# Expert rows: scattered whole into one region per expert, tiles loaded by plain DMA; shared down products moved behind the next item's gate and up products

### What does this kernel compute?

```python
def _L1_ffn_ref(hidden_states, router_w, bias, gate_w, up_w, down_w, sh_gate_w, sh_up_w, sh_down_w):
    x = hidden_states.reshape(-1, D)
    topk_idx, tw = _route(x, router_w, bias)      # 4 of 16 experts for each token, and their weights
    combine = (jax.nn.one_hot(topk_idx, E, dtype=tw.dtype) * tw[..., None]).sum(1)
    h = jnp.einsum('td,edf->etf', x, gate_w)
    u = jnp.einsum('td,edf->etf', x, up_w)
    y = jnp.einsum('etf,efd->etd', jax.nn.silu(h) * u, down_w)
    routed = jnp.einsum('etd,te->td', y, combine)
    sh = jax.nn.silu(x @ sh_gate_w) * (x @ sh_up_w) @ sh_down_w
    return (routed + sh).reshape(hidden_states.shape)
```

### Which lines change?

The normed row, the token number and the 16 routing weights now stand together in one row of 288 numbers of `xm`. GpSimd scatters that whole row (1,152 bytes) for each choice into `rows_dram`, which has a region of 4,224 rows for every expert. SyncE writes 128 padding rows behind the end of each region, and then loads the tiles of stage D with plain DMAs of 128 consecutive rows, eight tiles ahead at most. The small records, their gather and their transposes are gone; so are the store of `xm` and GpSimd's gather of each tile. The token number for the indirect add and the weight come out of the loaded tile, for the weight by two small VectorE instructions per tile. In `B_STEPS` the shared down products have a lag of 8 items, where it was 7, and ScalarE and VectorE follow.

```diff
+ROW = 288
+ID, ROUTE = DIM, DIM + 1
+REGION = TOKENS + P
+XG = 8
+assert ROUTE + EXPERTS <= ROW
 FS = 512
 KS = FS // P
 H = 2
 ITEMS = TILES // H
 B_PER = 4
 B_TURNS = ITEMS // B_PER
-WORK = 10752
+WORK = 10752 + 128
...
-        xm_dram = dram("xm_dram", (TOKENS + PAD_ROWS, DIM))
-
-
-        recs_dram = dram("recs_dram", ((EXPERTS * BLOCKS + 1) * P, 2))
+
+
+        rows_dram = dram("rows_dram", (EXPERTS * REGION + P, ROW))
...
-        xm = in_work_b.take([P, 2, H, DIM])
+        xm = in_work_b.take([P, 2, H, ROW])
...
         in_fc2 = Shelf(fc2_w[:].rearrange("p k n -> p (k n)"))
-        xg = in_fc2.take([P, G, DIM])
         xgT = in_fc2.take([P, G, KD, P])
+        in_work_d = Shelf(work[:, SLOT_TILES * EXPERTS:])
+        xg = in_work_d.take([P, XG, ROW])
...
-        B_STEPS = [("fc1", 1), ("xxT", 2), ("gu", SHARED_LAG), ("o", 3), ("count", 4), ("down", SHARED_LAG),
+        B_STEPS = [("fc1", 1), ("xxT", 2), ("gu", SHARED_LAG), ("down", SHARED_LAG + 1), ("o", 3), ("count", 4),
                    ("v", 2), ("u", 2), ("fc2", 1),
...
+            def end_regions(g, j):
+
+                if isinstance(g, int) and item(g, j) == ITEMS - 1:
+                    sp.wait_ge(zeros_stored, 48)
+                    sp.wait_ge(ends_known, 1)
+                    for n in range(EXPERTS):
+                        end = sp.value_load(end_rows[0:1, n:n + 1], min_val=0, max_val=EXPERTS * REGION - P)
+                        sp.dma_start(rows_dram[bass.ds(end, P), :], pad_rows[:]).then_inc(pads_in, 16)
+
+            def load_rows(t):
+                row = sp.value_load(tile_rows[t % P:t % P + 1, t // P:t // P + 1], min_val=0, max_val=EXPERTS * REGION)
+                sp.dma_start(xg[:, t % XG, :], rows_dram[bass.ds(row, P), :]).then_inc(rows_loaded[t % XG], 16)
+
+            def first_rows(g, j):
+
+                if isinstance(g, int) and item(g, j) == ITEMS - 1:
+                    sp.wait_ge(rows_known, 1)
+                    for k in range(2):
+                        sp.wait_ge(h3_stored[k], 16 * ITEMS + 16)
+                        sp.wait_ge(rows_scattered[k], ITEMS // 2 * (16 * TOP * H))
+                    sp.wait_ge(b_read["xmT"], ITEMS)
+                    sp.wait_ge(pads_in, 16 * EXPERTS)
+                    for t in range(XG):
+                        load_rows(t)
+
+            pipeline(sp, B_TURNS, B_PER, [(load_h1, 0), (load_experts, 0), (store_shared, SHARED_LAG + 2), (store_h3, 4),
+                                          (load_down, 4), (end_regions, 5), (first_rows, 6)], peel=3)
 
             for j in range(2):
                 sp.wait_ge(h3_stored[j], 16 * ITEMS + 16)
                 sp.wait_ge(sh_stored[j], 16 * ITEMS + 16)
-                sp.wait_ge(xm_stored[j], 16 * ITEMS + 16)
+            for t in range(XG, SLOT_TILES):
+                sp.wait_ge(added[t % G], ((t - XG) // G + 1) * 16)
+                load_rows(t)
...
             def scatter(g, j):
 
-                at_least(pool, recs_done, (item(g, j) + 1) * 3)
+                at_least(pool, xm_done, (item(g, j) + 1) * H)
+                at_least(pool, rows_made, (item(g, j) + 1) * 3)
                 pool.sem_inc(pool_fence, 1)
                 for t in range(H):
                     for k in range(TOP):
-                        rec = recs[:, j % 2, t, k, :]
                         pool.indirect_dma_start(
-                            recs_dram, bass.IndirectOffsetOnAxis(ap=rec[:, 0:1], axis=0),
-                            rec[:, 1:3].bitcast(F32), None).then_inc(recs_scattered[j % 2], 16)
-                at_least(pool, recs_scattered[(j - 1) % 2], (g * (B_PER // 2) + (j + 1) // 2) * (16 * TOP * H))
-                pool.sem_inc(recs_free, 1)
-
-            pool.wait_ge(recs_begun, 32)
+                            rows_dram, bass.IndirectOffsetOnAxis(ap=to_rows[:, j % 2, t, k:k + 1], axis=0),
+                            xm[:, j % 2, t, :], None).then_inc(rows_scattered[j % 2], 16)
+
             pipeline(pool, B_TURNS, B_PER, [(scales1, 0), (residual2, 2), (scales3, 3), (residual1, 0), (scales2, 1),
                                             (scatter, 4)])
 
-
+            pool.wait_ge(zeros_stored, 48)
             for k in range(2):
-                pool.wait_ge(recs_scattered[k], ITEMS // 2 * (16 * TOP * H))
-            pool.wait_ge(tables_known, 1)
-            for c in range(2):
-                pool.indirect_dma_start(slot_recs[:, c, :], None, recs_dram.rearrange("(b x) c -> b (x c)", x=P),
-                                        bass.IndirectOffsetOnAxis(ap=block_rows[:, c:c + 1], axis=0)
-                                        ).then_inc(slot_recs_in, 16)
-
-
-            pool.wait_ge(rows_done, 2)
-            pool.wait_ge(zeros_stored, 48)
-            for j in range(2):
-                pool.wait_ge(xm_stored[j], 16 * ITEMS + 16)
-
-            def gather(g, j):
+                pool.wait_ge(h3_stored[k], 16 * ITEMS + 16)
+                pool.wait_ge(sh_stored[k], 16 * ITEMS + 16)
+
+            def add_out(g, j):
 
                 t = g * GD + j
-                at_least(pool, d_written["xgT"], t + 1 - G)
-                pool.sem_inc(pool_fence, 1)
-                pool.indirect_dma_start(xg[:, j % G, :], None, xm_dram,
-                                        bass.IndirectOffsetOnAxis(ap=slot_rows[:, t:t + 1], axis=0)
-                                        ).then_inc(gathered[j % G], 16)
-
-            def add_out(g, j):
-
-                t = g * GD + j
-                if t == 0:
-                    for k in range(2):
-                        pool.wait_ge(h3_stored[k], 16 * ITEMS + 16)
-                        pool.wait_ge(sh_stored[k], 16 * ITEMS + 16)
                 pool.wait_ge(d_read["down"], t + 1)
                 at_least(pool, added[(j - 2) % G], (g * 2 + ((j - 2) // G + 1)) * 16)
                 pool.sem_inc(pool_fence, 1)
                 pool.indirect_dma_start(out if j % 2 == 0 else odd_out,
-                                        bass.IndirectOffsetOnAxis(ap=slot_rows[:, t:t + 1], axis=0),
+                                        bass.IndirectOffsetOnAxis(ap=xg[:, j % XG, ID:ID + 1].bitcast(I32), axis=0),
                                         y[:, j % G, :], None, compute_op=ALU.add).then_inc(added[j % G], 16)
 
-            pipeline(pool, D_TURNS, GD, [(gather, 0), (add_out, 6)], peel=D_TURNS)
+            pipeline(pool, D_TURNS, GD, [(add_out, 0)], peel=D_TURNS)
...
-                    if c >= 2:
-                        was_read(act, g, "gu", j, c - 2)
+                    was_read(act, g, "gu", *((j, c - 2) if c >= 2 else (j - 1, KS - 2 + c)))
...
-                at_least(dve, xm_stored[j % 2], (g * 2 + j // 2) * 32 + 16)
-                normed(xm[:, j % 2], res3[:, j % 2], 2, j, 0, xm_done)
+                at_least(dve, rows_scattered[j % 2], (g * 2 + j // 2) * (16 * TOP * H))
+                normed(xm[:, j % 2, :, 0:DIM], res3[:, j % 2], 2, j, 0, xm_done)
...
-                do(dve.scalar_tensor_tensor(out=tw[:], in0=tw[:], scalar=ROUTE_SCALE, in1=w_sum[:].unsqueeze(2)
-                                            .to_broadcast([P, H, EXPERTS]), op0=ALU.mult, op1=ALU.mult))
-
+                xm_now = xm[:, j % 2]
+                dve.scalar_tensor_tensor(out=xm_now[:, :, ROUTE:ROUTE + EXPERTS], in0=tw[:], scalar=ROUTE_SCALE,
+                                         in1=w_sum[:].unsqueeze(2).to_broadcast([P, H, EXPERTS]), op0=ALU.mult,
+                                         op1=ALU.mult).then_inc(rows_made, 1)
+                dve.tensor_copy(xm_now[:, :, ID].bitcast(I32), token_row[:, span(item(g, j) * H, H)]
+                                ).then_inc(rows_made, 1)
                 do(dve.tensor_tensor(is_choice[:], rank_e[:].unsqueeze(2).to_broadcast([P, H, TOP, EXPERTS]),
                                      rank_no[:].unsqueeze(1).to_broadcast([P, H, TOP, EXPERTS]), ALU.is_equal))
-                do(dve.tensor_tensor(picked[:], is_choice[:], tw[:].unsqueeze(2)
-                                     .to_broadcast([P, H, TOP, EXPERTS]), ALU.mult))
-
-                at_least(dve, recs_free, item(g, j) + 1)
-                recs_f = recs[:, j % 2].bitcast(F32)
-                dve.tensor_reduce(recs_f[:, :, :, 2], picked[:], AX.X, ALU.add).then_inc(recs_done, 1)
-                dve.tensor_copy(recs_f[:, :, :, 1], token_row[:, span(item(g, j) * H, H)].unsqueeze(2)
-                                .to_broadcast([P, H, TOP])).then_inc(recs_done, 1)
-                at_least(dve, recs_done, item(g, j) * 3 + 2)
-                assert choosing.n == 24, choosing.n
+                at_least(dve, rows_made, item(g, j) * 3 + 2)
...
-                (norm_h2, 2), (stats_h1, 0), (choose, 4), (shared_hidden, SHARED_LAG), (h3_made, 3), (place, 4),
-                (slot_tables, 4), (slot_lists, 6), (shared_out, SHARED_LAG),
+                (norm_h2, 2), (stats_h1, 0), (choose, 4), (shared_out, SHARED_LAG + 1), (shared_hidden, SHARED_LAG), (h3_made, 3), (place, 4),
```

(135 more changed lines are left out.)

23 lines of the change are left out of this document (7 added, 16 removed).

### What did one profiled run look like?

One profiled execution on the slowest core, in us unless ns is written; L12 is line 12 of the kernel. 1 busy time (PEld: TensorE's weight loads), 2 busy tenths in 40 slices (PEclk: granted clock), 3 DMA queues, 4 the chain that ended last, 5 costly groups with the idle time before them and its releaser, 6 DMA issues.

```text
span 1514.7 us, 30232 instructions
## 1 busy us (share of the span) xinstructions
PE 1392.5 (92%) x10516; PEld 1207.5 (80%) x10516; DVE 752.7 (50%) x1928; ACT 636.5 (42%) x1314; POOL 835.6 (55%) x1049
## 2 busy tenths in 40 slices
PE   7999999975999999999999999889999998999990
PEld 6888888864778888888888887679988888888880
DVE  6777777741376755555555555732222222232220
ACT  1555655551323433332333332216555555555540
POOL 5444444412435644444555535337888888888872
PEclk9999999997999999999999999999999999999995
DMA  8532222206011111111111001514544545455448
GB/s 303 165 129 96 95 97 97 80 15 257 0 36 28 23 29 29 29 29 29 29 28 28 21 22 22 133 42 81 85 84 82 84 83 83 83 84 84 84 77 121
DMA packets 74940, 113.88 MB, mean 75 GB/s; under 512 B 15250, under 2 KB 59923, under 8 KB 74067
## 3 DMA queue, kind: packets, MB, share of 16 engines
q0 software_dynamic: 36000, 42.36, 17.0%
q1 hardware_dynamic: 34226, 65.99, 14.2%
q10 hardware_dynamic: 4608, 4.20, 0.8%
HBM read 75.80 MB, written 40.90 MB: 77 GB/s over the span
## 4 chain that ended last, share of the span: by engine, by line
PE 57%; DMA 28%; DVE 5%; issue 5%; POOL 3%; ACT 1%; SPq 0%; POOLq 0%; DVEq 0%; ACTq 0%
PE ps L1543 17%; PE ps L1550 16%; DMA odd_out<-o_w,slot_rows 13%; DMA out<-o_w,slot_rows 13%; PE ps L1429 5%; PE ps L1449 3%; PE ps L1496 2%; PE ps L1512 2%; PE ps L1460 2%; PE ps L1485 2%; PE ps L1592 2%; PE ps L1536 1%; PE ps L1473 1%; PE ps L1437 1%; DMA fc_w<-xm_dram,slot_rows 1%
## 5 line engine op out<-in xcount | busy, mean ns | idle before, releaser
L1688 PE MATMUL ps<-fc_w 128*128 128x128 f32 x2304 | 283.4, 277 | 0.3 <-ACT fc_w L994 0.3
L1688 PEld LDWEIGHTS ps<-fc_w 128*128 128x128 f32 x2304 | 271.1, 193 | 0.5 <-ACT fc_w L994 0.5
L1394 DVE TENSOR_TENSOR uv_w<-uv_w,ps 128x256 f32<-128x256 f32 x144 | 60.7, 422 | 315.6 <-ACT uv_w L1012 315.6
L840 POOL DMA_INDIRECT fc_w<-xm_dram,slot_rows x144 | 141.7, 984 | 60.9 <-issue 40.2
L1004 ACT ACTIVATE fc_w<-expert_gu 128x1024 f32 x144 | 152.2, 1057 | 40.0 <-issue 40.0
L810 POOL DMA_INDIRECT recs_dram<-recs x128 | 129.2, 1009 | 51.3 <-issue 44.1
L743 POOL TENSOR_TENSOR b_var<-b_mv,eps_col 128x2 f32<-128x2 f32 x48 | 9.7, 202 | 254.4 <-DVE b_mv L1146 254.2
L1705 PE MATMUL ps<-expert_d,uv_w 128*128 x576 | 149.1, 381 | 0.1
L854 POOL DMA_INDIRECT out<-o_w,slot_rows x72 | 114.3, 1588 | 26.2 <-issue 22.8
L854 POOL DMA_INDIRECT odd_out<-o_w,slot_rows x72 | 114.3, 1587 | 22.5 <-issue 21.3
L1550 PE MATMUL ps<-work,sh_gu 128*128 128x256 f32 x512 | 117.0, 388 | 4.7 <-DVE work L1223 4.7
(11 more groups left out here) (207 smaller groups left out, 2599.0 us busy)
## 6 DMA issues: line engine op xcount, KB each, us to landing
expert_gu<-in_x SPq DMA_DIRECT2D x32, 384.0 KB, 3.8
expert_gu<-in_xT SPq DMA_DIRECT2D x32, 384.0 KB, 3.0
h_dram<-work ACTq DMA_DIRECT2D x32, 128.0 KB, 1.7
work<-h_dram SPq DMA_DIRECT2D x32, 128.0 KB, 3.0
out<-work SPq DMA_DIRECT2D x32, 128.0 KB
xm_dram<-work SPq DMA_DIRECT2D x32, 128.0 KB
odd_out<-work SPq DMA_DIRECT2D x32, 128.0 KB, 2.4
expert_d<-in_expert_d SPq DMA_DIRECT2D x1, 4096.0 KB, 23.1
```

Source lines behind the costliest of these rows:

```text
L840: pool.indirect_dma_start(xg[:, j % G, :], None, xm_dram, bass.IndirectOffsetOnAxis(ap=slot_rows[:, t:t + 1], axis=0)).then_inc(gathered[j ...
L1394: dve.tensor_tensor(hT[:, j % G].rearrange("p k t -> p (k t)"), act_g[:, j % G, :], ps[:, b, FE:2 * FE], ALU.mult).then_inc(d_read["gu"], 1)
L1688: ins = pe.matmul(ps[:, b, c * P:(c + 1) * P], w_now[:, j % 2, k, c * P:(c + 1) * P], xgT[:, j % G, k, :], start=(k == 0), stop=(k == KD - 1))
```

### How fast was the old version?

| | before |
|---|---|
| median of 3 runs | 1519.62 us |
| the profiled execution | 1516.44 us |
| its span | 1514.7 us |
| PE busy | 1392.5 us (92%) |
| POOL busy | 835.6 us (55%) |
| DVE busy | 752.7 us (50%) |
| ACT busy | 636.5 us (42%) |

### What was predicted before the run?

The prediction took GpSimd to bound stage D before the change and TensorE after it. Stage D 43, seam 7 and tail 2 sum to 52 us, 1519.6 - 52 = 1468 us, range 1453 to 1492.

### What happened to the run time?

The kernel now needs 2.7% less time.

| | before | after |
|---|---|---|
| median | 1519.15 us (4 runs, 1517.28 to 1520.70) | 1478.03 us (4 runs, 1477.52 to 1479.45) |
| span of the profiled execution | 1514.7 us | 1477.7 us |
| PE busy | 1392.5 us (92%) | 1384.5 us (94%) |
| POOL busy | 835.6 us (55%) | 683.5 us (46%) |

The time went to 0.9733 of before, with a 95% interval of 0.9721 to 0.9745, which is 41 us less. The forecast was 1468 us.

What follows compares the result with a forecast made beforehand.

Steps and rivals of the forecast that it cites:

- The main term, stage D: Stage D: without the gather TensorE, not GpSimd, sets the pace, 2.87 instead of 3.17 us per tile; 43 us less.
- The chain of adds: Stage D: same-parity adds each land in 3.8 us; two tiles need about 4 us, under TensorE's 5.74 us.
- The seam between stages B and D: Before stage D: most of TensorE's 4.7 and 2.1 us idle returns without record gather and with later down products; 7 us.
- Stage B, forecast unchanged: Steady stage B: TensorE busy 100 us of 100, so fewer stores and VectorE instructions bring nothing; larger scatters find room.
- the strongest way in which the forecast could have failed: Stage B: larger scatters make items take 46 us, not about 40; 96 us more, 1564 us; chance of slower 0.05.
- The tail: End of stage D: adds no longer trail TensorE, 1 to 3 us less, entered in the sum as 2 us.

### Why was the prediction right, and where its terms were off?

The forecast was 1468 us with a range of 1453 to 1492; the kernel took 1478.03 us, down from 1519.15.

*The main term, stage D, forecast 43 us: right.* The main cause of the measured gain is that GpSimd no longer issues a gather for each of the 144 tiles. Before, the gather (0.98 us), the indirect add (1.59) and their issue (2 x 0.30) filled its time and set 3.17 us per tile; TensorE needs 2.87. The adds fell behind TensorE until each started about 7 us after its tile was weighed, and from then on TensorE had to wait. Stage D, from the first turn of a tile to the landing of the last add, went from 461.3 to 420.1 us, 41.2 less. With the gather put back into the changed kernel, its rows read by nobody, a tile took 3.20 us and the kernel 1525.2 us: all of the gain was lost, although TensorE did not wait for that gather. 144 times GpSimd's period gives that time within 0.3 us. That GpSimd's time counts, and not the DMA traffic, rests on the rows: in both kernels with a gather GpSimd waits about 0.30 us ahead of each instruction and hardly ever longer, and its indirect add takes 1.59 us beside the gather and 1.55 without it. No run separates the two. With a GpSimd addition of 128x512 numbers in place of the gather, which has no DMA traffic, a tile took 3.03 us and the kernel 1504.1 us, but the addition also slowed VectorE's selection of the weight from 0.22 to 2.31 us, VectorE was busy 99.9 us of 100 and TensorE's down products followed it, so that run does not price GpSimd's time.

*The chain of adds, forecast as harmless: right.* Adds of one parity follow one another. One landed in 3.8 us before and after, and two tiles take 5.74 us.

*The seam between stages B and D, forecast 7 us less: this step failed.* The forecast read TensorE's idle time of 4.7 and 2.1 us in two stretches before stage D as the price of the records' gather and of the waits ahead of the shared products, and gave both back. But from the mixer's products of the last item to the first turn of a tile the kernel took 1022.66 - 945.21 = 77.45 us before and 1029.17 - 950.75 = 78.42 us after. The kernel before, TensorE at the seam:

```profile
978.05 3.72 PE L1543 MATMUL ps<-sh_d,work 128*128 128x256 f32 x16 [2.08 <-DVE work L1217]
984.64 7.14 PE L1550 MATMUL ps<-work,sh_gu 128*128 128x256 f32 x32 [2.88 <-DVE work L1223]
...
1004.66 0.75 PE L1648 MATMUL ps<-ident,mix_w 128*128 128x128 f32 x4 [0.20 <-DMA mix_w<-recs_dram,block_rows]
```

The changed kernel, the same place:

```profile
971.77 0.89 PE L1533 MATMUL ps<-ident,work 128*128 128x128 f32 x4 [3.79 <-DVE work L1145]
...
990.93 7.14 PE L1547 MATMUL ps<-work,sh_gu 128*128 128x256 f32 x32 [2.98 <-DVE next_row L1296]
...
1024.62 3.72 PE L1540 MATMUL ps<-sh_d,work 128*128 128x256 f32 x16 [2.37 <-DVE work L1212]
```

TensorE had waited 0.20 us for the records' gather, so its going could bring no more than that and the 0.75 us of transposes. The waits of 2.1 us for VectorE's shared hidden rows and 2.9 us for its copy of the shared output did go, but others came: 3.8 us for the last normed rows, 3.0 us for VectorE's work on the row numbers, 2.4 us ahead of the very last down products. Idle time at a seam has several releasers behind one another, and taking one away uncovers the next. With the shared down products in their old place and only the new dispatch, the same stretch took 77.75 us: the going of the records' gather brought nothing there. The first tiles were not among them: SyncE issued their loads from 1012.9 us on, 16 us ahead of the first turn.

*The moved down products.* While the pipeline fills, TensorE makes one set of down products less (3.45 us earlier at item 5), and at the end it makes it up, mostly in time that was idle: the seam takes 78.43 us with them moved and 77.75 with them in the old place. Compared with the lost step of the next point out of both kernels, 1475.04 us with them in the old place and 1471.68 us moved, they are worth 3.4 us. As the change has them the kernel is 3 us slower than with them in the old place, because of that step.

*Stage B, forecast unchanged: right for its pace, but a step that costs 6.5 us was missed.* Items stand 39.26 us apart in both kernels, and the scatters of whole rows land in 2.5 us (median) with no wait behind them. That was the strongest way in which the forecast could have failed, with 1564 us, and nothing of it came. But one step of the loop, the first of its second pass, takes 45.73 us. There TensorE idles 3.6 us with no releaser while blocks of instructions are fetched, and then runs below full clock (0.53 granted from 725 to 730 us). Between 690 and 840 us the changed kernel fetches 8 such blocks and the kernel before 1. Eight narrow products ahead of the loop, which begin it 32 instructions later, as in the kernel before, brought the count back to 1 and the time from 1478.0 to 1471.7 us. In the kernel with the down products in their old place, which has no such stretch, a shift of 224 instructions brought it (46.06 us for the same step, 9 blocks). So the place of the loop in TensorE's program was shown to decide it. The change shifted that place without meaning to: with the first down products one item later, the part of the program ahead of the loop is 32 instructions shorter. What exactly fits or does not fit was not tried.

The Trainium skill, page "Runtime: NRT & Kernel Launch", section "Instruction fetch mechanics", says that each engine streams its program in blocks of 16 KiB, 256 instructions, that TensorE holds 2,048, and that a taken branch whose target is outside the current window of two pages waits until that page is fetched. The traces agree on the size of a block (0.13 MB in 8 packets) and on the place of the stall: the first pass of the loop ends at 720.77 us, and the idle 2.16 us begin there, where the loop branches back. They differ on when such a branch waits: the kernel before, and the changed one with its loop 32 instructions later, take the same branch back over more than 1,600 matmuls and weight loads without an idle time; the measurement decides. The shift of 224 is 32 short of a block of 256, so it brings the loop to the same place within a block as in the changed kernel.

*The tail, forecast 1 to 3 us less because the adds no longer trail TensorE: it happened, but was counted twice.* The last add landed 9.2 us behind the end of TensorE's last product before and 5.6 us after. That is part of the 41.2 us of stage D, as 144 times GpSimd's period already reaches to the last add. So 43 + 2 = 45 us of the forecast stand against 41.2. From the landing of the last add to the end, where the four closing DMAs stand and nothing was forecast, the time went from 30.7 to 28.4 us; no run shows why.

Without the fetched blocks the kernel takes 1471.7 us, 3.7 us from the forecast. That nearness is partly luck. In the profiles the filling of the pipeline and the seam together brought 3.15 - 0.97 = 2.2 of the 7 us, and stage D with its tail 41.2 of 45; on the other side the end gave 2.3 us that nobody forecast, and the kernel before was 2.7 us faster in its profiled execution than in its median.

### What carries over to other kernels?

For each stage, compare the period of the engine that never waits with the bare period of TensorE: the difference times the number of tiles is what moving that engine's work elsewhere brings (here 41.2 us measured for 43). It already holds what the engine trails at the end. Idle time at a seam of two stages is not a sum to be given back; look at who would be waited for next, and give a piece of it only where the releaser named in the rows is the one that goes. When a kernel with a hardware loop gains a stretch of idle time without a releaser after an edit elsewhere, count its instruction fetches in the loop's second pass before looking for a cause in the data. When work is put on an engine to fill its time, read the rows of the other engines too before the run is taken as the price of that time.

### What did the runs show of the hardware?

- A loop of TensorE that was fetched once for both passes in one kernel was fetched again (8 blocks) in another whose loop begins 32 instructions earlier; it cost 6.5 to 6.8 us in the first step of the second pass, of which 3.6 to 3.8 us were idle, from the branch back on. Behind them the granted clock was 0.51 to 0.53 over 5 us.
- A GpSimd addition of 128x512 numbers took 1.27 us ahead of the first tile of stage D and 1.85 us in its midst, and there VectorE's selection of a weight on 128x16 numbers (two inputs in SBUF) took 2.31 us where it took 0.22 without the addition. The Trainium skill, page "GPSIMD Engine Reference", section "Specifications", says that GpSimd's interfaces to SBUF are shared with VectorE, with contention where a VectorE instruction has two SBUF inputs; this trace agrees, with these numbers.
- An indirect scatter cost GpSimd 1.0 us for rows of 8 bytes and for rows of 1,152 bytes alike (1009 and 1002 ns).
- 56 narrow products, run after an idle stretch, took 24.0 us for 112 matmul records, 0.21 us each, at a granted clock of 0.50.
